# A graph network kernel with its opening loads joined and reordered and all its steps placed anew

**Profiler page.** The page is one execution under the profiler, slowest core; times in us unless marked ns, Lnnn a source line. Parts: engine busy times, 40 slices in busy tenths (PEclk is TensorE's granted clock), DMA queues, the critical chain, the costliest instruction groups (busy, mean ns, idle before and its releaser), DMA issues.

```text
span 120.5 us, 4133 instructions; the slowest of 8 cores (116.1 to 120.5 us)
## 1 busy us (share of the span) xinstructions
PE 93.9 (78%) x1572; PEld 84.5 (70%) x1572; DVE 87.1 (72%) x272; ACT 53.3 (44%) x138; POOL 84.3 (70%) x116
## 2 busy tenths in 40 slices
PE   6908899769799949999976998955999788597100
PEld 6905579549698949898866987955999677596100
DVE  1024669999999986978999889799479735748310
ACT  1202295724538515473634393742147634445400
POOL 0087022883995995969959879975577689767883
PEclk9985559999999999999999999998699999999955
DMA  3795250111101211111101111301110212100011
GB/s 88 161 240 154 50 163 3 25 25 30 25 12 29 45 24 34 29 36 29 28 8 33 33 37 25 76 5 33 38 33 9 46 38 57 38 19 8 7 42 46
DMA packets 14533, 5.61 MB, mean 47 GB/s; under 512 B 11178, under 2 KB 14126, under 8 KB 14510
## 3 DMA queue, kind: packets, MB, share of 16 engines
q1 hardware_dynamic: 13958, 4.58, 16.7%
q0 software_dynamic: 256, 0.52, 1.4%
q10 hardware_dynamic: 296, 0.20, 0.7%
HBM read 2.53 MB, written 0.52 MB: 25 GB/s over the span
## 4 chain that ended last, share of the span: by engine, by line
PE 26%; DMA 16%; POOL 15%; DVE 15%; SPq 12%; issue 9%; ACT 5%; POOLq 1%; ACTq 0%
DMA ustack<-parts 11%; SPq L382 10%; PE Z L576 9%; POOL mlo L824 6%; DMA adj_in<-in_adj_turned_dram 5%; DVE mrest L981 4%; POOL out_dram L865 4%; PE PU L538 3%; PE PS L553 3%; ACT m L695 3%; DVE parts L974 3%; DVE take L948 3%; PE Z L581 2%; POOL parts L818 2%; PE Z L579 2%
## 5 line engine op out<-in xcount | busy, mean ns | idle before, releaser
L824 POOL TENSOR_TENSOR mlo<-mrest 128x512 bf16<-128x512 f32 (+1 forms) x45 | 43.5, 975 | 13.1 <-DVE mrest L981 12.9
L576 PE MATMUL Z<-parts,take 128*128 128x128 bf16 x528 | 47.0, 221 | 6.3 <-DMA ustack<-parts 6.1
L576 PEld LDWEIGHTS Z<-parts,take 128*128 128x128 bf16 x528 | 37.7, 99 | 8.0 <-issue 7.4
L695 ACT ACTIVATE m<-Z 128x512 f32<-128x512 f32 (+1 forms) x48 | 26.8, 560 | 30.6 <-PE Z L581 30.1
L981 DVE SCALAR_TENSOR_TENSOR mrest<-Z,m 128x512 f32<-128x512 f32 (+1 forms) x48 | 30.6, 639 | 9.9 <-ACT m L695 9.4
L581 PE MATMUL Z<-ustack,CB 99*128 99x128 bf16 x165 | 36.8, 223 | 0.0
L553 PE MATMUL PS<-Wparts,m 128*128 128x48 bf16 (+4 forms) x176 | 18.8, 183 | 1.1 <-issue 0.9
L948 DVE TENSOR_TENSOR take<-RK,CB 128x112 bf16<-128x112 f32 (+9 forms) x88 | 19.0, 278 | 0.0
L553 PE MATMUL PS<-Wparts,mlo 128*128 128x48 bf16 (+4 forms) x176 | 18.7, 182 | 0.0
L553 PE MATMUL PS<-Wparts,mrest 128*128 128x48 bf16 (+4 forms) x176 | 18.6, 182 | 0.0
L818 POOL TENSOR_TENSOR parts<-uvrest,parts 128x256 bf16<-128x256 f32 x14 | 9.8, 702 | 10.6 <-ACT parts L681 10.6
(11 more groups left out here) (90 smaller groups left out, 149.5 us busy)
## 6 DMA issues: line engine op xcount, KB each, us to landing
ustack<-parts SPq DMA_DIRECT2D x90, 24.0 KB, 1.9
CB<-in_tables_bf_dram SPq DMA_DIRECT2D x2, 352.0 KB, 5.8
adj_in<-in_adj_turned_dram SPq DMA_DIRECT2D x1, 256.0 KB, 4.4
x_in<-in_x_dram SPq DMA_DIRECT2D x1, 256.0 KB, 4.2
adj_in<-in_adj_turned_dram SPq DMA_DIRECT2D x2, 64.0 KB, 4.1
w1T<-in_w_turned_dram ACTq DMA_DIRECT2D x1, 128.0 KB, 3.7
adj_in<-in_adj_turned_dram SPq DMA_DIRECT2D x1, 128.0 KB, 5.3
x_in<-in_x_dram SPq DMA_DIRECT2D x1, 128.0 KB, 5.2
```

Source lines behind the costliest of these rows:

```text
L576: mm(o, take[:, g, 128 * t:128 * t + 128], parts[:, s, p, D:2 * D], start=(p == 0), stop=False)
L695: nc.scalar.activation(m[:, k % 2, tiles, :], Z[q][:, 0:tiles.stop - tiles.start, :], ACT.Relu).then_inc(m_ok[q], 1)
L824: P.tensor_tensor(mlo[:, k % 2, tiles, :], rest, top(rest), ALU.subtract).then_inc(mlo_ok[q], 1)
```

**Starting point.**

| | us |
|---|---|
| median of 3 runs | 123.5 (122.27 to 123.75) |
| profiled execution, its own time | 122.33 |
| profiled execution, span of its slowest core (core 5) | 120.5 |
| spans of all cores | 116.1 to 120.5 |
| busy of 120.5: TensorE 93.9, VectorE 87.1, GpSimd 84.3, ScalarE 53.3 | |

**Reference program.**

```python
for l in range(2):
    ai = jnp.einsum('bnd,od->bno', h, w1[l][:, :d])
    aj = jnp.einsum('bnd,od->bno', h, w1[l][:, d:])
    m = jax.nn.relu(ai[:, :, None, :] + aj[:, None, :, :] + b1[l])
    m = jnp.einsum('bijd,od->bijo', m, w2[l]) + b2[l]
    m = m * adj_mask[..., None]
    h = h + m.sum(axis=2)
x = _layernorm(x + h, axis=-1)
```

**Change tried.** Adjacency and x are loaded in three pieces instead of four, the first of two graphs; the mask table goes ahead of the second x load; ScalarE's queue loads the biases ahead of x and the weights. Entries of PLACE change for nearly every step (a selection here; the rest move by a few slots), the products of zeros are 94 instead of 69, and VectorE makes one more third part of a relu, that of turn 9, quad 0. LO_BY_DVE stays the same, so turns 11 and 12 are the only ones whose lo is VectorE's, and the other entries of dve_lo have no effect.

```diff
--- before.py
+++ after.py
@@ -100,56 +100,56 @@
 
 
 PLACE = dict(
-    dve_nzT=[-30, -30, -28, -8, 49],
-    pe_key=[-27, -26, -15, 18, 56],
-    dve_place=[-30, -30, -12, 18, 56],
-    pe_adj1=[-26, -19, 5, 22, 59],
-    act_adj1=[-30, -22, 4, 22, 60],
-    pe_xT=[-26, -16, 6, 23, 63],
-    act_xT=[-27, -17, 6, 24, 62],
-    pe_adj2=[-26, -17, 7, 23, 61],
-    act_adj2=[-27, -22, 7, 24, 60],
-    dve_nz=[-30, -17, 4, 24, 59],
-    pe_rank=[-25, -2, 8, 28, 64],
-    dve_rank=[-30, -8, 7, 27, 62],
...
-    act_every=[-16, -11, -6],
...
-    dve_take0=[-13, -2, 9, 22, 28, 58, 74, 82],
-    dve_take1=[-19, 1, 7, 9, 38, 44, 64, 84],
-    dve_take2=[-18, -4, 11, 21, 36, 56, 72, 93],
...
-    pe_uv=[-26, -16, 7, 9, 22, 26, 37, 46, 61, 64, 73, 82, 93, 97, 116, 120],
-    act_hi=[-26, -8, 7, 8, 24, 27, 40, 46, 61, 66, 78, 84, 91, 97, 117, 119],
-    dve_rest=[-24, -7, 7, 10, 24, 27, 41, 46, 61, 64, 75, 82, 92, 95, 115, 123],
-    act_mid=[-19, -5, 8, 13, 27, 33, 43, 48, 62, 72, 80, 89, 98, 108, 118, 124],
-    pool_lo=[-3, -1, 7, 16, 24, 29, 42, 49, 60, 68, 77, 84, 109, 109, 117, 120],
...
-    dve_sT=[18, 26, 34, 43, 50, 62, 72, 80, 85, 95, 104, 113, 124, 131, 140, 152],
-    pe_msg=[20, 29, 43, 50, 55, 66, 76, 82, 94, 105, 109, 118, 129, 137, 143, 152],
...
-    act_y=[56, 77, 96, 108, 124, 136, 142],
...
-    dve_stats=[74, 108, 136, 144, 167],
-    pool_rstd=[75, 111, 144, 144, 151],
...
-    pool_store=[82, 117, 150, 151, 152],
-    act_centre=[79, 113, 140, 148],
-    act_out=[80, 114, 150, 155],
+    dve_nzT=[-30, -28, -27, -5, 46],
+    pe_key=[-29, -27, -2, 18, 56],
+    dve_place=[-29, -28, -11, 17, 55],
+    pe_adj1=[-28, -18, 4, 22, 61],
+    act_adj1=[-30, -18, 3, 22, 61],
+    pe_xT=[-26, -21, 5, 23, 62],
+    act_xT=[-30, -20, 6, 23, 61],
+    pe_adj2=[-26, -13, 7, 24, 62],
+    act_adj2=[-30, -8, 7, 24, 61],
+    dve_nz=[-28, -17, 5, 24, 61],
+    pe_rank=[-25, -8, 9, 27, 64],
+    dve_rank=[-26, -12, 8, 26, 63],
...
+    act_every=[-24, -6, -5],
...
+    dve_take0=[-22, -11, 11, 22, 28, 59, 74, 81],
+    dve_take1=[-14, 3, 8, 9, 39, 43, 65, 83],
+    dve_take2=[-24, 0, 9, 19, 35, 56, 73, 93],
...
+    pe_uv=[-25, -18, 8, 9, 22, 26, 40, 46, 60, 64, 72, 80, 91, 95, 115, 119],
+    act_hi=[-30, -3, 7, 7, 22, 27, 40, 49, 59, 67, 72, 81, 93, 96, 114, 120],
+    dve_rest=[-24, -5, 8, 9, 22, 26, 42, 50, 60, 66, 74, 86, 92, 95, 117, 122],
+    act_mid=[-19, 1, 8, 8, 25, 33, 44, 52, 62, 74, 81, 90, 95, 97, 118, 124],
+    pool_lo=[-7, 0, 6, 7, 22, 29, 42, 50, 60, 71, 76, 91, 110, 110, 117, 120],
...
+    dve_sT=[15, 25, 33, 43, 50, 62, 69, 78, 88, 95, 104, 114, 125, 130, 140, 158],
+    pe_msg=[20, 31, 41, 50, 55, 66, 75, 82, 99, 103, 109, 118, 129, 137, 143, 159],
...
+    act_y=[57, 74, 102, 110, 125, 136, 152],
...
+    dve_stats=[73, 108, 137, 152, 158],
+    pool_rstd=[74, 110, 136, 148, 148],
...
+    pool_store=[81, 119, 140, 149, 161],
+    act_centre=[77, 110, 142, 165],
+    act_out=[84, 118, 154, 167],
 )
 
-WARM_FIRST = 40
-WARM_AFTER = {("key", 0): 13, ("rank", 0): 6, ("xT", 1): 7, ("rank", 1): 3}
+WARM_FIRST = 42
+WARM_AFTER = {("key", 0): 14, ("key", 1): 8, ("adj2", 0): 11, ("adj1", 1): 9, ("adj2", 1): 7, ("rank", 1): 3}
 
 NORMS = [(0, 1), (2, 3), (4, 5), (6,), (7,)]
 
 LO_BY_DVE = {11, 12}
-MLO_BY_DVE = {(11, 2), (12, 0), (15, 2)}
+MLO_BY_DVE = {(9, 0), (11, 2), (12, 0), (15, 2)}
 
 LAST = 3 * UNITS + 24
 COUNT_AT = 3 * UNITS - 24
@@ -283,7 +283,7 @@
          b1_in) = [sem(s) for s in "key_in rank_in rankc_in ident_in mask_in pick_in w2_in w_in b1_loaded b1_in".split()]
         w1_in = [sem(f"w1_in{l}") for l in range(LAYERS)]
 
-        LOADS = [(0, 1), (1, 2), (2, 4), (4, GRAPHS)]
+        LOADS = [(0, 2), (2, 4), (4, GRAPHS)]
         adj_loaded = [sem(f"adj_loaded{i}") for i in range(len(LOADS))]
         x_loaded = [sem(f"x_loaded{i}") for i in range(len(LOADS))]
         load_of = [next(i for i, (a, b) in enumerate(LOADS) if a <= g < b) for g in range(GRAPHS)]
@@ -390,10 +390,8 @@
             table(CBu, cb, KEY_B, RANK_B, rank_in)
             table(CBu, cb, RANK_B, TAKE_B, rankc_in)
             load_adj(1)
+            table(CBu, cb, TAKE_B, MASK_B, mask_in)
             load_x(1)
-            table(CBu, cb, TAKE_B, MASK_B, mask_in)
-            load_adj(2)
-            load_x(2)
             table(CBu, cb, MASK_B, MASK_B + SLOTS, pick_in)
             sp.dma_start(w2T[:, :, :], w2_turned).then_inc(w2_in, 16)
             sp.dma_start(w1T[:, 1, :], w1_turned[:, 1, :]).then_inc(w1_in[1], 16)
@@ -404,8 +402,8 @@
                 o = ustack[96:99, HOLD * l:HOLD * l + HOLD, :, :].rearrange("p s b d -> p (s b) d")
                 sp.dma_start(o, b1mix[96:99, 1, l:l + 1, :].broadcast_to((3, HOLD * len(BLOCKS), D))).then_inc(b1_in, 16)
             sp.dma_start(CF[:, :], cf).then_inc(ident_in, 16)
-            load_adj(3)
-            load_x(3)
+            load_adj(2)
+            load_x(2)
             for k in range(UNSTACKED, len(TURNS)):
                 stack(k)
 
@@ -775,11 +773,11 @@
                 prepare(3 * n + 1)
                 prepare(3 * n + 2)
 
-            act.dma_start(x_in[:, 0:1, :], x_v[:, 0:1, :]).then_inc(x_loaded[0], 16)
-            act.dma_start(w1T[:, 0, :], w1_turned[:, 0, :]).then_inc(w1_in[0], 16)
             b1_rows = b1.rearrange("(a l) d -> a l d", a=1)
             act.dma_start(b1row[0:1, :, :], b1_rows).then_inc(b1_loaded, 16)
             act.dma_start(b1row[96:99, :, :], b1_rows.broadcast_to((3, LAYERS, D))).then_inc(b1_loaded, 16)
+            act.dma_start(x_in[:, 0:2, :], x_v[:, 0:2, :]).then_inc(x_loaded[0], 16)
+            act.dma_start(w1T[:, 0, :], w1_turned[:, 0, :]).then_inc(w1_in[0], 16)
             for n in range(BEFORE, UNITS):
                 unit(n)
             for n in range(3 * UNITS, LAST): prepare(n)
```

More of the change, by code:

```diff
@@ L102 @@
 PLACE = dict(
-    dve_nzT=[-30, -30, -28, -8, 49],
-    pe_key=[-27, -26, -15, 18, 56],
-    dve_place=[-30, -30, -12, 18, 56],
-    pe_adj1=[-26, -19, 5, 22, 59],
-    act_adj1=[-30, -22, 4, 22, 60],
-    pe_xT=[-26, -16, 6, 23, 63],
-    act_xT=[-27, -17, 6, 24, 62],
-    pe_adj2=[-26, -17, 7, 23, 61],
-    act_adj2=[-27, -22, 7, 24, 60],
-    dve_nz=[-30, -17, 4, 24, 59],
-    pe_rank=[-25, -2, 8, 28, 64],
-    dve_rank=[-30, -8, 7, 27, 62],
-    pool_adj=[-14, 5, 10, 35, 66],
-    act_every=[-16, -11, -6],
@@ L117 @@
[L117 to L121, removed]
-    dve_take0=[-13, -2, 9, 22, 28, 58, 74, 82],
-    dve_take1=[-19, 1, 7, 9, 38, 44, 64, 84],
-    dve_take2=[-18, -4, 11, 21, 36, 56, 72, 93],
-    pe_value=[9, 14, 25, 31, 54, 67, 80, 100],
-    dve_W=[7, 12, 24, 29, 53, 64, 81, 100],
-    pe_uv=[-26, -16, 7, 9, 22, 26, 37, 46, 61, 64, 73, 82, 93, 97, 116, 120],
@@ L128 @@
-    act_hi=[-26, -8, 7, 8, 24, 27, 40, 46, 61, 66, 78, 84, 91, 97, 117, 119],
-    dve_rest=[-24, -7, 7, 10, 24, 27, 41, 46, 61, 64, 75, 82, 92, 95, 115, 123],
-    act_mid=[-19, -5, 8, 13, 27, 33, 43, 48, 62, 72, 80, 89, 98, 108, 118, 124],
-    pool_lo=[-3, -1, 7, 16, 24, 29, 42, 49, 60, 68, 77, 84, 109, 109, 117, 120],
-    dve_lo=[1, 8, 10, 25, 27, 41, 56, 63, 69, 81, 89, 90, 98, 119, 127, 143],
-    dve_sT=[18, 26, 34, 43, 50, 62, 72, 80, 85, 95, 104, 113, 124, 131, 140, 152],
-    pe_msg=[20, 29, 43, 50, 55, 66, 76, 82, 94, 105, 109, 118, 129, 137, 143, 152],
@@ L135 @@
-    dve_h=[19, 28, 40, 47, 68, 82, 100, 116],
-    act_y=[56, 77, 96, 108, 124, 136, 142],
-    pool_hsum=[19, 44, 56, 56, 68, 101, 101, 134],
-    dve_stats=[74, 108, 136, 144, 167],
-    pool_rstd=[75, 111, 144, 144, 151],
-    dve_out=[167],
-    pool_store=[82, 117, 150, 151, 152],
-    act_centre=[79, 113, 140, 148],
-    act_out=[80, 114, 150, 155],
-)
-WARM_FIRST = 40
-WARM_AFTER = {("key", 0): 13, ("rank", 0): 6, ("xT", 1): 7, ("rank", 1): 3}
+    dve_nzT=[-30, -28, -27, -5, 46],
+    pe_key=[-29, -27, -2, 18, 56],
@@ new lines @@
+    dve_place=[-29, -28, -11, 17, 55],
[8 more added lines that the diff above has]
+    dve_rank=[-26, -12, 8, 26, 63],
+    pool_adj=[-21, 5, 5, 29, 66],
+    act_every=[-24, -6, -5],
+    pe_rowsum=[3, 12, 25, 53, 88],
+    act_rowsum=[-2, 9, 26, 53, 90],
+    pool_base=[-4, 18, 25, 56, 86],
@@ new lines @@
+    pe_index=[36, 46, 48, 81, 108],
+    dve_index=[36, 45, 45, 80, 105],
+    dve_take0=[-22, -11, 11, 22, 28, 59, 74, 81],
+    dve_take1=[-14, 3, 8, 9, 39, 43, 65, 83],
+    dve_take2=[-24, 0, 9, 19, 35, 56, 73, 93],
+    pe_value=[9, 15, 25, 31, 51, 67, 80, 104],
+    dve_W=[8, 13, 24, 28, 53, 65, 80, 103],
+    pe_uv=[-25, -18, 8, 9, 22, 26, 40, 46, 60, 64, 72, 80, 91, 95, 115, 119],
+    act_hi=[-30, -3, 7, 7, 22, 27, 40, 49, 59, 67, 72, 81, 93, 96, 114, 120],
+    dve_rest=[-24, -5, 8, 9, 22, 26, 42, 50, 60, 66, 74, 86, 92, 95, 117, 122],
@@ new lines @@
+    act_mid=[-19, 1, 8, 8, 25, 33, 44, 52, 62, 74, 81, 90, 95, 97, 118, 124],
+    pool_lo=[-7, 0, 6, 7, 22, 29, 42, 50, 60, 71, 76, 91, 110, 110, 117, 120],
+    dve_lo=[-6, -6, 21, 21, 36, 40, 55, 65, 73, 83, 90, 90, 97, 108, 124, 135],
```

(16 more changed lines are left out.)

**After the run.** The edit saved 5.7% of the run time.

The changed kernel takes 116.91 us (median of 4 runs, 116.44 to 117.96), against 123.62 us (122.27 to 124.77) before in the same comparison: a ratio of 0.9426, 95% interval 0.9374 to 0.9478, faster by 5.7%. Two further executions of the changed kernel, outside this median, took 118.27 and 119.50 us. The profiled executions are 116.62 and 122.33 us, their slowest cores 114.8 and 120.5 us.

A forecast was written before the change was run, and what follows sets the result against it. The prediction took a load, graph 1's adjacency, to bound the opening. From 123.5 us it summed -2.5 (opening), +0.7 (middle) and -0.3 (end) to 121.4, then -0.7 (clock) to 120.7 us, range 118.3 to 123.2.

The forecast's parts named there:

- Where it is bound: Opening: a load bounds the kernel, not an engine; VectorE's second compare sits 5.04 us idle until graph 1's adjacency lands.
- Both end the wait: Opening: joined first load and graph 0's placement ahead of the second compare; placement can begin near 5.6 us instead of 8.8.
- The opening, -2.5 us: Start of the kernel: wait ended by load and order, less costs of the joined load, later inputs and an earlier compare.
- The deductions: Opening: joined load may give back 0.3 us; x and w1 come later; compare of graphs 2 and 3 precedes first rank step.
- The clock's part of it, -0.7 us: Opening, TensorE: more products of zeros keep the clock nearer full when U and V run, -0.7 us.
- The middle, +0.7 us: From 20 to 45 us, waits for stacked U may swallow some shift; one more VectorE third part adds about 0.55 us.
- a full queue only loses: Middle: VectorE is busy 24.36 of 25 us, so one more third part adds about 0.55 us to a full queue.
- The end, -0.3 us: GpSimd at the end: scatters of graphs 4 and 5 start earlier but put graph 6's scale behind them, -0.3 us.

**Why the gain was more than twice what was predicted.**

The kernel before was held in its opening: VectorE's queue had the compare of graph 1 ahead of the placement of graph 0, and the adjacency of graph 1 landed only at 8.38 us. The prediction named this and forecast 120.7 us (-2.9); measured were 116.91 us (-6.7), below its range. The main cause of the measured gain is the joined, earlier load: with the loads alone the kernel took 118.85 us against 123.17, 4.3 of the 6.7 us (ratio 0.9622, interval 0.9327 to 0.9916; the mean span over cores fell from 118.5 to 114.4 us). It took away the wait and, with it, the half-speed clock behind the wait; how its gain divides between the two stays open. The steps that failed are the size of the opening, with its clock term, and the sign of the middle. Point by point:

- **Where it is bound (the opening waits for a load, VectorE's second compare first): right.** In the changed kernel the second compare no longer waits 5.04 us, and the first Z unit starts at 14.56 instead of 17.90 us.
- **"Both end the wait" (the joined load, and the placement moved ahead of the compare): wrong for the second.** With the opening's places alone the kernel took 122.48 us against 123.17, ratio 0.9988. The second key still stood in TensorE's queue ahead of the turned x and started at 8.37 us behind the same load. An order had to be checked on both engines, and only one was.
- **The opening, -2.5 us and -0.7 for the clock: mis-sized, the largest miss.** The new opening (loads, places and zeros) with the old middle and end took 117.38 us against 123.17, 5.8 less where 3.2 was forecast; in the changed kernel the first relu came 4.2 us sooner. The deductions were guesses for single items: the joined load let the compare start at 3.23 us instead of 3.12, so it cost 0.1 and not 0.3. The compare of graphs 2 and 3 did cost, 2.08 us of idle time on VectorE; with the loads alone, where it doesn't wait ahead of the rank step, the first Z started 0.9 us sooner still (medians 13.4 against 14.2) but the first relu 1.7 us later, since VectorE then waited 2.45 us for the last adjacency load. New places are worth little without the loads (mean span 118.0 against 118.5). With them they move that wait out of the way, but loads, places and zeros together have a mean span of 113.8 us against 114.4 for the loads alone, and without 38 of the zeros the changed kernel (118.54 us) is no faster than the loads alone beyond the noise.
- **The clock's part of it, -0.7 us: too small.** Before, TensorE idled 3.08 us and its clock was granted at half (1.2 GHz) from about 9 to 18 us; U and V took 1.22 us there against 0.70 after, and the product that turns x 0.45 against 0.30. (The forecast set these 1.22 us, which are for two products, beside 484 ns, the mean of a single one; two took 0.61 to 0.68 us later in the same trace.) The term was credited to the added zeros, but the loads alone, with none added, brought the clock of 8 to 20 us from 0.57 to 1.00 on seven of eight cores. Without 38 of the zeros the changed kernel took 118.54 us, 1.6 more. Filling the wait with zeros and leaving it in place gave 121.88 us against 122.45, ratio 0.9890; but that kept the clock at 1.00 on three cores of eight only, and these three had spans of 113.8 to 115.4 us, near the 114.3 of the loads alone. So the low clock may have cost more than the wait itself, which no run here separates. The Trainium skill, TensorE: Matmul & The Clock Gate, section HAM oscillation, tells of the same sequence, a wait for a load that drops the clock so that the next work starts slowly; the trace agrees (5 5 5 in the clock row before, 9 in those slices after).
- **The middle, +0.7 us: wrong sign.** It assumed that later waits would swallow part of the shift and that one more third part on VectorE costs its length. Little was swallowed: with the old middle the new opening kept 3.5 us of its 3.9 to the end of the span, and TensorE's idle time for the stacked U fell from 6.1 to 3.1 us (slowest cores, before and after). The new middle and end alone gained 0.9 us of mean span (117.6 against 118.5), and on top of the new opening 1.1 (112.7 against 113.8); in the time of the slowest core (122.17 against 123.17) a gain can't be told from noise. One row that was overlooked stood in the trace of before: one VectorE instruction of turn 11 took 3.16 us (2.16 to 3.16 over the cores) beside 0.41 of its twin in turn 12, while GpSimd worked without a pause; after, it takes 0.50 (0.41 to 0.53). That it makes up the gain was not tried. A range built on "a full queue only loses" left this out.
- **The end, -0.3 us: near in size, by luck.** From the last relu to the end of the span it is 11.4 us before and 11.3 after (medians over the cores). The scatters did move ahead of the last two scale steps, as forecast. But two larger effects cancel: from the last relu to the last sum on VectorE (sT) it is 1.3 us more after (3.6 against 2.3), with VectorE's third part of that relu at 1.40 us instead of 0.57 beside a GpSimd instruction, and from there to the end 1.5 us less.

The parts add up in mean spans: 118.5 us before, 114.4 with the loads, 113.8 with the places and zeros of the opening, 112.7 with the middle and end. The steps after the first are small and rest on two executions each. How the middle's gain divides among its moves stays open, and so does why the cores of one execution differ by nearly 4 us in the changed kernel (111.0 to 114.8 us).

**What to carry to other kernels.**

When an engine waits for a load in the opening, look at every in-order queue that holds work of the later item ahead of the earlier item's: moving it in one queue may only move the wait to the next engine, as here, while bringing the load forward freed both. Price an opening wait by what stands behind it at the clock that the wait leaves, not by the wait alone. And before pricing the middle, compare the shortest and longest duration of each row: an instruction that takes eight times its twin (3.16 us against 0.41 here) is a gain that a reordering may bring. Do the same with the kernel after: here a new one had come in at the end (1.40 us against 0.57).

**What the runs showed of the hardware.**

- What is issued ahead of a load delays its landing here. The adjacency of graph 1 (64 KB), issued at 2.60 us behind three tables, was waited for until 8.38 us; joined with graph 0's at the head of the queue, the same 64 KB were there at 3.23 us, 0.1 us later than graph 0's alone. In its old place graphs 2 and 3 (128 KB), issued at 2.68 us, landed at 10.95. The Trainium skill, DMA: Bandwidth & Descriptors, section Issuing engines are not separate DMA queues, says that loads started by any engine run on the same 16 DMA engines and interleave; the trace agrees in that x and w1, on ScalarE's queue, took 4.3 and 5.7 us to land after the change (2.2, at half the size of x, and 3.7 before).
- A VectorE instruction with both inputs in SBUF took 3.16 us instead of 0.41 when it started beside 3.2 us of unbroken GpSimd work (77.46 to 80.64 us), and ended 0.3 us after that work. Another, in the changed kernel, took 1.40 us instead of 0.57 beside one GpSimd instruction of 1.03 us.
- The granted clock differed from core to core with the same instructions: with the wait filled with zeros, cores 0, 2 and 4 kept 1.00 from 8 to 20 us, and cores 1, 5, 6 and 7 fell to 0.72 or 0.73.
